# Layer 2 of a fused graph network: own rows added by TensorE, coefficients multiplied by ScalarE

### Which function is being tuned?

```python
K = 16; ALPHA = 0.1
row = concatenate([edge_index[0], loop]); col = concatenate([edge_index[1], loop])
deg = segment_sum(ones_like(col), col, N)
norm = (rsqrt(deg)[row] * rsqrt(deg)[col])[:, None]
h = x
for _ in range(K):
    h_neighbors = segment_sum(norm * h[row], col, N)
    h = 0.9 * h_neighbors + 0.1 * x
...
x = layernorm(x + layer2(x))
```

### What was edited?

In layer 2, each bank for the way back is begun by a matrix product of the identity with the own rows scaled by the root (`XS`), and the sums are then accumulated on top by products instead of transposes. `T` holds the rest of the own rows: in the first pass the input times `dinv`, later the table rows of the pass before. VectorE adds bank and `T` into `T`; ScalarE multiplies `T` by the coefficient in place, in four operations; SyncE stores `T`. The update of `T` from `O` and `XS` is gone, and so are the `O` buffers of this layer. The last pass adds ten times `XS` to `T` and then the bank.

```diff
@@ TensorE
+                def add_own(q):
+                    if q < NGP:
+                        pe.wait_ge(split, q + 1)
+                    if q >= RB:
+                        pe.wait_ge(summed.sem, summed.at + q - RB + 1)
+                    nc.tensor.matmul(b_bank(q)[:, 0:GD], self.ident[:, :], group(XS, q % NGP), start=True, stop=False,
+                                     skip_group_check=True)
+
                 def turn_back(q):
+                    if smooth:
+                        add_own(q)
                     pe.wait_ge(scanned.sem, scanned.at + q + 1)
+                    if smooth:
+                        for u in range(U):
+                            last = nc.tensor.matmul(b_bank(q)[:, u * D:(u + 1) * D], W[q % RW][:, u:GE:U],
+                                                    self.ident[0:D, 0:D], start=False, stop=True, skip_group_check=True)
+                        return last
@@ ScalarE
+                def scale(p, g):
+                    q = p * NGP + g
+                    act.wait_ge(summed.sem, summed.at + q + 1)
+                    for t in range(g * U, (g + 1) * U):
+                        x = tile(group(T, g), t)
+                        last = a.activation(x, x, ACT.Copy, scale=self.coef_d[:, t:t + 1])
+                    last.then_inc(made.sem, 1)
...
                         if p < final:
+                            for n in backs(g):
+                                if smooth:
+                                    scale(p, n)
                             if g < NGP:
                                 background("act", act, p, g)
@@ VectorE, sum_up
+                    there = group(T, g)
                     if p == 0:
                         dve.wait_ge(split, g + 1)
...
+                    else:
+                        dve.wait_ge(made.sem, made.at + q - NGP + 1)
+                        r = (q - NGP) % RO
+                        dve.wait_ge(stored[r].sem, stored[r].at + 16 * stores_before(r, q - NGP + 1))
                     if p == final:
...
+                        link(v.scalar_tensor_tensor(out=there, in0=group(XS, g), scalar=10.0, in1=there, op0=ALU.mult,
+                                                    op1=ALU.add))
-                    v.tensor_tensor(out=o, in0=b, in1=group(T, g), op=ALU.add).then_inc(summed.sem, 1)
+                    v.tensor_tensor(out=there, in0=b, in1=there, op=ALU.add).then_inc(summed.sem, 1)
@@ VectorE, pass_on and update
-                        dve.wait_ge(summed.sem, summed.at + q + 1)
-                        of, by = o, self.coef_d
+                        return
...
-                    if smooth:
-                        v.tensor_tensor(out=there, in0=o, in1=group(XS, g), op=ALU.add).then_inc(ready.sem, 1)
@@ SyncE
-                                sp.dma_start(rows_of(tables[at:at + TR, :], n), O[q % RO][:, :]
+                                sp.dma_start(rows_of(tables[at:at + TR, :], n), O[q % RO][:, :] if power else group(T, n)
                                              ).then_inc(stored[q % RO].sem, 16)
```

More of the change, by code:

```diff
@@ L1566, in passes @@
             G = [tmp(f"g{r}", [P, GD]) for r in range(RG)]
-            O = [tmp(f"o{r}", [P, GD]) for r in range(RO)]
+            O = [tmp(f"o{r}", [P, GD]) for r in range(RO * power)]
             W = [tmp(f"w{r}", [D, GE]) for r in range(RW)]
@@ L1749, in weigh @@
                     for t in range(g * U, (g + 1) * U):
-                        to, of = (tile(Z[g % 2], t),) * 2 if conv else (tile(group(T, g), t), tile(O[q % RO], t))
-                        last = a.activation(to, of, ACT.Copy, scale=by[:, t:t + 1])
+                        x = tile(Z[g % 2] if conv else group(T, g), t)
+                        last = a.activation(x, x, ACT.Copy, scale=by[:, t:t + 1])
                     last.then_inc(kept.sem, 1)
@@ L1840, in sum_up @@
                         return
-                    free(dve, q)
+                    there = group(T, g)
                     if p == 0:
                         dve.wait_ge(split, g + 1)
-                    if RO <= q:
-                        dve.wait_ge(ready.sem, ready.at + min(q - RO + 1, updates))
-                    o = O[q % RO][:, :]
+                    else:
+                        dve.wait_ge(made.sem, made.at + q - NGP + 1)
+                        r = (q - NGP) % RO
+                        dve.wait_ge(stored[r].sem, stored[r].at + 16 * stores_before(r, q - NGP + 1))
                     if p == final:
[L1848 to L1852, removed]
-                    v.tensor_tensor(out=o, in0=b, in1=group(T, g), op=ALU.add).then_inc(summed.sem, 1)
+                        link(v.scalar_tensor_tensor(out=there, in0=group(XS, g), scalar=10.0, in1=there, op0=ALU.mult,
+                                                    op1=ALU.add))
+                    v.tensor_tensor(out=there, in0=b, in1=there, op=ALU.add).then_inc(summed.sem, 1)
                 def pass_on(p, g):
@@ L1858, in pass_on @@
                     at = slice(g * U, (g + 1) * U)
-                    o = O[q % RO][:, :].rearrange("p (u d) -> p u d", d=D)
                     if power:
+                        o = O[q % RO][:, :].rearrange("p (u d) -> p u d", d=D)
                         if back_at(g) == NGP:
@@ L1877, in update @@
                     dve.wait_ge(made.sem, made.at + q + 1)
-                    if smooth:
-                        v.tensor_tensor(out=there, in0=o, in1=group(XS, g), op=ALU.add).then_inc(ready.sem, 1)
-                    elif p == 0:
+                    if p == 0:
                         v.tensor_copy(there, o).then_inc(ready.sem, 1)
@@ L1957, in _ @@
                         own_rows = group(T, g).rearrange("p (u d) -> p u d", d=D)
-                        by_root, by_both = (x[:, g * U:(g + 1) * U].unsqueeze(2).to_broadcast([P, U, D])
-                                            for x in (self.root_d, self.both))
+                        by_root, by_dinv = (x[:, g * U:(g + 1) * U].unsqueeze(2).to_broadcast([P, U, D])
+                                            for x in (self.root_d, self.dinv_d))
                         link(v.tensor_tensor(out=group(XS, g).rearrange("p (u d) -> p u d", d=D), in0=own_rows, in1=by_root,
                                              op=ALU.mult))
-                        v.tensor_tensor(out=own_rows, in0=own_rows, in1=by_both, op=ALU.mult).then_inc(split, 1)
+                        v.tensor_tensor(out=own_rows, in0=own_rows, in1=by_dinv, op=ALU.mult).then_inc(split, 1)
                 for p in range(K):
@@ L1972, in _ @@
                             for n in updated(g):
-                                update(p, n)
+                                if power:
+                                    update(p, n)
                             if g < NGP:
                                 background("dve", dve, p, g)
-                        update(p, NGP - 1)
+                        if power:
+                            update(p, NGP - 1)
                         continue
@@ L2061, in passes @@
         made.at += {"power": K * NGP, "smooth": updates}.get(mode, 0)
-        ready.at += {"power": K * NGP, "smooth": updates}.get(mode, 0)
+        ready.at += K * NGP * power
         summed.at += 0 if power else K * NGP
```

### What does the profiler show before the change?

The page is one execution under the profiler, slowest core; times in us unless marked ns, Lnnn a source line. Parts: engine busy times, 40 slices in busy tenths (PEclk is TensorE's granted clock), DMA queues, the critical chain, the costliest instruction groups (busy, mean ns, idle before and its releaser), DMA issues. The chain is left out here.

```text
span 11390.7 us, 78126 instructions
## 1 busy us (share of the span) xinstructions
PE 4110.0 (36%) x18774; PEld 3116.6 (27%) x18774; DVE 5187.7 (46%) x12631; ACT 2329.7 (20%) x6130; POOL 7292.7 (64%) x7464
## 2 busy tenths in 40 slices
PE   6870083333333333211333333333333332222532
PEld 4650072222222222211222222222222222112532
DVE  6970153333344435543555555554444444344433
ACT  6870062100001100231100011111100100034422
POOL 6877665666676666556666666666666666665565
PEclk8775555555555555555555555555555555555555
DMA  6542134333333333322333333333333333322211
GB/s 116 152 134 15 34 81 83 86 83 84 82 90 92 88 85 86 86 82 58 87 89 87 88 88 93 92 94 88 92 86 90 89 87 85 80 68 63 74 35 30
DMA packets 898061, 941.13 MB, mean 83 GB/s; under 512 B 372013, under 2 KB 783303, under 8 KB 897511
## 3 DMA queue, kind: packets, MB, share of 16 engines
q1 hardware_dynamic: 671673, 612.69, 17.8%
q0 software_dynamic: 225792, 323.35, 14.2%
q10 hardware_dynamic: 144, 0.10, 0.0%
HBM read 554.57 MB, written 408.76 MB: 85 GB/s over the span
## 5 line engine op out<-in xcount | busy, mean ns | idle before, releaser
L1658 POOL DMA_INDIRECT l_g<-tab,l x2940 | 2846.7, 968 | 1710.7 <-issue 839.6
L1826 DVE TENSOR_TENSOR_SCAN l_w<-l_m,l_w,bank 96x512 f32<-96x512 bf16 x1248 | 1587.2, 1272 | 3951.5 <-remote 2632.1
L1658 POOL DMA_INDIRECT l_g<-tab,XM x1764 | 1701.7, 965 | 948.4 <-issue 511.8
L1695 PE MATMUL bank<-ident,l_w 96*128 96x96 f32 x5096 | 1075.7, 358 | 2500.5 <-DVE l_w L1826 1361.4
L1684 PE MATMUL bank<-ident,l_g 128*96 128x128 f32 x5096 | 1230.3, 389 | 1017.8 <-issue 454.5
L1695 PEld LDWEIGHTS bank<-ident,l_w 96*128 96x128 f32 x5096 | 833.4, 221 | 2791.0 <-DVE l_w L1826 1502.9
L1684 PEld LDWEIGHTS bank<-ident,l_g 128*96 128x96 f32 x5096 | 898.6, 187 | 1378.6 <-issue 749.4
L280 PE MATMUL bank<-tail_up,v 96*96 96x500 f32 (+1 forms) x298 | 296.4, 1098 | 1460.1 <-DVE tail_up L271 861.4
L344 ACT ACTIVATE tail_sc<-tail_mv,eps_x 125x4 f32<-125x4 f32 (+1 forms) x149 | 44.3, 297 | 3742.0 <-issue 3329.6
L280 PEld LDWEIGHTS bank<-tail_up,v 96*96 96x96 f32 x298 | 59.5, 259 | 1494.1 <-DVE tail_up L271 879.1
L317 PE MATMUL bank<-ident,tail_up 96*125 96x96 f32 (+1 forms) x596 | 159.0, 421 | 817.0 <-issue 504.9
(11 more groups left out here) (293 smaller groups left out, 10200.3 us busy)
## 6 DMA issues: line engine op xcount, KB each, us to landing
tab<-l_o SPq DMA_DIRECT2D x1176, 192.0 KB
l_m<-mask_d SPq DMA_DIRECT2D x784, 96.0 KB
l_m<-mask_s SPq DMA_DIRECT2D x490, 96.0 KB
l_g<-tab,l POOLq DMA_INDIRECT x2940
l_g<-tab,XM POOLq DMA_INDIRECT x1764
x3t<-XM SPq DMA_DIRECT2D x98, 192.0 KB
XM<-in_x_dram SPq DMA_DIRECT2D x100, 187.5 KB
x_meta<-in_x_dram SPq DMA_DIRECT2D x25, 750.0 KB
```

Of the source, the lines that this page charges most:

```text
L1658: nc.gpsimd.indirect_dma_start(out=tile(G[q % RG], t), out_offset=None, in_=tables[0:table_at + (2 - p % 2) * TR, :] if p else first, in_o ...
L1695: last = nc.tensor.transpose(b_bank(q)[:, u * D:(u + 1) * D], W[q % RW][:, u:GE:U], self.ident[0:D, 0:D])
L1826: v.tensor_tensor_scan(out=W[q % RW][:, :], data0=masks[q % RM][:, :], data1=a_bank(q)[0:D, :], initial=W[(q - 1) % RW][:, GE - 1:GE] if q ...
```

### How long did it take before?

| what | value |
|---|---|
| time, median of 3 runs | 11,382.46 us (11,379.11 to 11,407.25) |
| the profiled execution: own time, span | 11,392.47 us, 11,390.7 us |
| GpSimd (POOL) busy | 7292.7 us, 64% |
| VectorE (DVE) busy | 5187.7 us, 46% |
| TensorE (PE) matmul busy | 4110.0 us, 36% |
| ScalarE (ACT) busy | 2329.7 us, 20% |
| TensorE clock granted, mean | 0.569 of full speed |

### What did the forecast say?

The prediction took GpSimd's gathers to bound the passes. Savings of 76 us in its waits for TensorE and 10 us at the turns, some 85 us in all, gave 11,300 us, range 11,190 to 11,430 us.

### What happened to the run time?

Run time stayed within half a per cent, up by 0.46%.

| kernel | time, median | ratio to before, 95% interval |
|---|---|---|
| before | 11,394.75 us (25 runs) | |
| changed | 11,447.52 us (25 runs) | 1.0046 [1.0035, 1.0057] |

What follows compares the result with a forecast made beforehand.

Steps and rivals of the forecast that it cites:

- What bounds the passes: Layer 2's first fifteen passes: GpSimd, four gathers per group, sets the pace at 5 us or more a group; VectorE and TensorE need less.
- The price of TensorE's work: Per group in layer 2: a product of 384 columns, about 0.8 us, hidden before the wait for the background's merge.
- The turn of a pass: Last five groups: TensorE's 2.4 us replaces VectorE's 2.7 us each, saving 1.5 us; less ScalarE's 0.8, 10 us over fifteen passes.
- ScalarE's share: At the turn of a pass: its three last multiplications in a row give back about 0.8 us.
- The 80 waits within the passes: GpSimd waiting for TensorE, itself behind VectorE's merge: each 0.95 us shorter, 76 us in all.
- The way to the other side: ScalarE's background work behind multiplications: 80 waits grow 1.4 us, turns 2 us, giving 11,520 us; slower by over 0.3%: 0.18.

### Why was the prediction wrong?

The forecast was 11,300 us, 85 us less; the kernel took 53 us more. The main cause is TensorE's longer way back for each group (the four blocks of sums that it turns back into rows), which shows at the turns of the passes, from a pass's last gather to the next pass's first. With TensorE's work as before, and the work taken from VectorE and given to ScalarE as in the diff, the kernel took 0.9943 of the time before; with TensorE's part as well it took 1.0046. Products in place of transposes make 0.7 of that 1.0% (a kernel with them but without the own rows took 1.0016), the own rows' product, with the faster clock that came with it, the rest.

**What bounds the passes** was read rightly in the main: GpSimd and its gathers. It was busy 610.4 us in 640 gathers from 7000 to 8000 us, against 605.9 us in 625 before.

**The price of TensorE's work** was the step that failed. The forecast counted the own rows' product as TensorE's only addition, at 0.8 us; it took 0.81 us at the faster of TensorE's two clock levels and 1.49 us at the slower, and 1.05 us on average from 7000 to 8000 us (167.4 us in 160 groups). It gave TensorE 2.4 us for each group at a turn. But the diff also turns four transposes of 32-bit data into four products, and these are eight matrix instructions: 2.18 us in place of 0.92 us, both at the lower clock (granted 0.50) and after a wait; in a row of groups without waits it was still 1.88 us at the upper level. TensorE so took 2.8 us a group, even at a granted clock of 0.98, and set the pace where VectorE had set 2.7 us, and nothing was left of VectorE's relief. Without TensorE's additions VectorE's scans came 1.64 us apart. The Trainium skill tells in "TensorE: Matmul & The Clock Gate", Terms, of a transpose mode of trn2 that is 4 times faster for FP32. Whether the transposes here are of that mode no run shows; they were 2.4 times as fast as the products (0.92 against 2.18 us), and the measurement decides.

**The turn of a pass** was to shorten by 0.7 us. It grew by 2.5 us on average in the fourteen later ones (450.3 to 485.8 us). The interval between the last two scans alone grew from 3.13 to 5.19 us. With one of the two ways back moved behind the last scan the kernel took 1.0043, as good as unchanged, since TensorE's work is in series there: the last scan came 2.4 us sooner after the one before it, and the next gather 2.3 us later after the last scan. ScalarE's share, foretold as 0.8 us, shows as 0.6 us from last scan to gather (7.30 us where VectorE multiplied and 7.89 us in the changed kernel).

**The first pass** was not looked at. There ScalarE also multiplies each gathered group before TensorE may transpose it. It now stands in a loop, ScalarE's two tasks, TensorE, scan, sum and ScalarE again. The changed kernel's timeline near the end of the first pass:

```profile
5563.40 0.53 DVE L1878 TENSOR_TENSOR T<-bank,T 128x384 f32<-128x384 f32 x1
5563.96 1.17 ACT L1765 ACTIVATE T<-T,coef_d 128x96 f32<-128x96 f32 x4 [2.50 <-DVE T L1878]
5565.04 1.15 ACT L1756 ACTIVATE l_g<-l_g,dinv_e 128x96 f32<-128x96 f32 x4
5566.25 1.09 PE L1684 MATMUL bank<-ident,l_g 128*96 128x128 f32 x4 [1.72 <-ACT l_g L1756]
...
5567.38 1.28 DVE L1853 TENSOR_TENSOR_SCAN l_w<-l_m,l_w,bank 96x512 f32<-96x512 bf16 x1 [3.45 <-PE bank L1684]
...
5568.57 0.53 DVE L1878 TENSOR_TENSOR T<-bank,T 128x384 f32<-128x384 f32 x1
5569.13 1.17 ACT L1765 ACTIVATE T<-T,coef_d 128x96 f32<-128x96 f32 x4 [2.94 <-DVE T L1878]
```

One round takes some 5 us (sum to sum 5563.40 to 5568.57), where the groups left over before came every 2.7 us. With TensorE's work as before and ScalarE multiplying, a round took as long, 5.17 us, so it is not TensorE's additions that set it. The first turn is 37.4 us against 21.5 us. Every kernel in which ScalarE multiplies has 37 to 41 us there, the one in which VectorE multiplies 21.8 us.

**The 80 waits within the passes**, 0.95 us less each and 76 us in all, were the forecast's main gain (the whole layer had 74 of them). The wait itself shortened as foretold: GpSimd's time behind TensorE's transposes fell from 185.1 to 100.8 us. But its waits with no named end rose from 387.9 to 511.8 us, and first to last gather, summed over the fifteen passes, is 4292.1 us against 4308.4. In the two kernels that leave TensorE's work as it was it is 4275.6 us (multiplication and update taken from VectorE) and 4284.1 us (multiplication alone). So taking this work from VectorE was worth 24 to 33 us within the passes, and the step from a shorter wait to a shorter pass is the second that failed.

**The way to the other side** that was named, 80 waits that grow by 1.4 us because ScalarE does its background work behind the multiplications, did not come; the 2 us at each turn that went with it did, for TensorE's reason more than ScalarE's: with VectorE multiplying, the fourteen turns still took 465.8 us against 450.3 before.

ScalarE's part alone is a gain of 0.57%: with VectorE as the pace, its relief brings the scans from 2.70 to 2.19 us apart, the fourteen turns lose 37.8 us and the passes 24.3. Beside TensorE's part the same move is a loss of 0.45%, some 51 us (1.0001 with VectorE multiplying, 1.0046 with ScalarE). The pace is TensorE's then, and the first turn (15.6 us) and the longer chain at the others (20.0 us) remain, less 9.2 us that the passes gain. That is about half of the 51 us; where the rest is, the two profiles do not show.

Two things stay open. The traces of the changed kernel and of the one before differ by 18.9 us ahead of layer 2; over all eight kernels that point lies between 5225.5 and 5261.3 us, lowest in the two in which VectorE multiplies. Executions of the kernel before alone spread over 71 us (11,354.52 to 11,425.98 us), and it wasn't tried whether the difference is more than chance. And the nameless waits of GpSimd are not explained.

### What carries over to other kernels?

Where a transpose becomes a product with the identity, count its instructions anew: in 32 bits it was eight for four here, and 2.4 times the time at the same clock. Compare durations of TensorE only with the granted clock beside them: in the changed kernel a faster clock hid part of the price. Before work is moved off the engine that sets the pace of a row of waiting groups, add up the pace of every other engine in that stretch; the gain ends at the next one. And look at each stage in which the receiving engine has another task, as in the first pass here.

### What did the runs show of the hardware?

The TensorE clock granted in layer 2's passes rose from 0.56 to 0.71. The two stretches of 4780 us, before and after (us, busy time and instructions of PE, PEld, DVE, ACT and POOL, then the granted clock, the share of DMA and GB/s):

```profile
5232.00:10012.00 4780.00, 1643.61 (x7150) 1180.08 (x7150) 2313.06 (x4201) 486.79 (x1142) 2998.73 (x3088) 0.56 0.33 88
```

```profile
5232.00:10012.00 4780.00, 2924.08 (x11458) 2314.16 (x11458) 1560.12 (x2721) 1301.30 (x4042) 2941.51 (x3081) 0.71 0.33 87
```

But the clock did not simply follow the busy time. The same stretch of the kernel with products for transposes but without the own rows' product, and then of the one with transposes followed by the own rows' product:

```profile
5232.00:10012.00 4780.00, 2527.79 (x9991) 2124.34 (x9992) 1561.54 (x2724) 1299.14 (x4038) 2944.65 (x3085) 0.54 0.31 87
```

```profile
5232.00:10012.00 4780.00, 2236.72 (x8658) 1428.63 (x8658) 1578.32 (x2740) 1313.58 (x4086) 2982.20 (x3126) 0.65 0.34 88
```

The first was busy on TensorE for 2527.79 us and was granted 0.54, the second for 2236.72 us and was granted 0.65. All four kernels with the own rows' product were granted 0.65 to 0.71 there, all four without it 0.54 to 0.56. Why, no run here shows.

The same transposes of gathered rows took 337 ns on average after and 382 ns before, and that did not make up for the added instructions.

Not expected was how late TensorE's signal arrives at times. In the kernel before, at the start of a pass:

```profile
6799.40 1.09 PE L1684 MATMUL bank<-ident,l_g 128*96 128x128 f32 x4 [1.96 <-issue]
...
6814.16 1.28 DVE L1826 TENSOR_TENSOR_SCAN l_w<-l_m,l_w,bank 96x512 f32<-96x512 bf16 x1 [16.64 <-remote]
...
6833.75 1.28 DVE L1826 TENSOR_TENSOR_SCAN l_w<-l_m,l_w,bank 96x512 f32<-96x512 bf16 x1 [15.49 <-remote]
6833.99 0.94 POOL L1658 DMA_INDIRECT l_g<-tab,l  x1 [6.23 <-remote]
```

The scan at 6833.75 us and the gather at 6833.99 us both wait for the signal of the transposes recorded at 6799.40 us, by their order in the program. They start within 0.3 us of each other, 33 us after those transposes, with nothing recorded on TensorE that would fill the last 17 us. Further on in a pass such holes come every six groups before and about every three after, shorter each; GpSimd's waits with no named end went from 116 to 169. The passes are almost equally long all the same. What holds the signal, or whether the records of TensorE are early, no run here shows.
